# Causal attention with relative keys on eight cores: 64-row score matmuls become 128-row matmuls with zeros

## The chip, the cores and the metric

One Trainium2 chip, all eight cores, one batch element of eight on each core; the cores exchange nothing. The metric is the device time of the slowest core in microseconds (us), as the median of several runs.

## The reference, cut to what matters

Per core: x is 2048 x 1024. A pre-norm attention layer with 16 heads of depth d = 64, causal, with relative keys and values, and then a pre-norm mixture of 8 experts with the best expert alone.

```
x = x + attn(layernorm(x));  x = x + moe(layernorm(x))

q, k, v = split(x @ w_attn)                       # 16 heads, d = 64
rel = tril(t - s)
att = q k^T / sqrt(d) + q . embk[rel]             # scores + relative keys
y   = softmax(causal(att)) v + softmax(...) . embv[rel]
out = y @ w_proj

expert = argmax(softmax(x @ Wr));  out = max_prob * (relu(x W1[expert]) W2[expert])
```

The score product and the relative-key product both contract over d = 64.

## The kernel before, in words

There are three stages on each core. First, layernorm, transposes and the q, k, v projections (`stage1`, PE lines L865, L884, L889). Then the attention over 16 query tiles of 128 rows and 16 heads, 256 units v = 16 i + h in the order of tile i and head h. Last, routing, the scatter of rows by expert, and 15 steps of the feed-forward layers (L1011, L989).

The attention's order is written out by hand in `attention_order` and every engine walks the same list, `stage2`. At step n it has, in this order: the score matmuls of head n in chunks of 512 keys ("qk", L909), the relative-key matmuls of head n + 10 ("r", L904, at most 1024 distances, two chunks), the exponential of head n - 1 on ScalarE ("exp", L612), the transposes of the probabilities of head n - 2 in groups of up to eight ("t", L865), and the products of a transposed group with v ("av", L925); then the relative values of head n - 8 ("yrel", L933). VectorE adds scores and relative keys and keeps the minimum of the negated sum (L732); VectorE and ScalarE share the copies of the transposed probabilities (L651), two to one. ScalarE copies the relative-key products to bf16 (L601).

The skew by distance is done through DRAM by the SyncE queue (SP), for two heads at a time: write the relative-key products ("rw", L494), read them back skewed ("rd", L504), write the probabilities skewed ("pw", L513), and read them back transposed ("bt", L522, two transposing DMAs). SP runs these in the order of the list and waits in that order. Once for each tile it also loads the residual rows ("xl", L529) and stores them after the projection ("xst", L533); a tile's output projection is L948, 16 matmuls of 512 columns, issued at step 16 i + 25.

In memory, two heads lie on the 128 partitions of one column block of q and of k: the even head on partitions 0 to 63, the odd one on 64 to 127. `qT` and `kT` take 64 partitions; the key table `ekr_sb` is there twice, once for each half. The scores have two PSUM banks, the relative keys two others. GpSimd (POOL) issues weight loads and is without work through the attention. `xt_sb` holds two tiles of the residual, in turns.

Of the kernel before, what the change touches and what calls it, by code (L numbers as in the profile page):

```python
# [8 lines left out]
F32 = mybir.dt.float32  # L9
# [7 lines left out]
T = 2048  # L17
C = 1024
# [118 lines left out]
def build():  # L137
# [57 lines left out]
    with ExitStack() as gctx:  # L195
# [6 lines left out]
        upper_sb = E(nc.sbuf_tensor("upper_sb", [128, 128], BF16))  # L202
        onesm_sb = E(nc.sbuf_tensor("onesm_sb", [128, 128], BF16))
        crow_sb = E(nc.sbuf_tensor("crow_sb", [128, NCROW], F32))
# [3 lines left out]
        wr_sb = E(nc.sbuf_tensor("wr_sb", [128, 64], BF16))  # L208
        ekr_sb = E(nc.sbuf_tensor("ekr_sb", [128, ND], BF16))
        evf_sb = E(nc.sbuf_tensor("evf_sb", [128, 64], F32))  # L210
        st_sb = E(nc.sbuf_tensor("st_sb", [128, 64], F32))
# [4 lines left out]
        lg_sb = E(nc.sbuf_tensor("lg_sb", [128, 128], F32))  # L216
        xt_sb = E(nc.sbuf_tensor("xt_sb", [128, 2 * C], F32))

# [19 lines left out]
        s_rd = [sem(f"s_rd{k}") for k in range(3)]  # L238
        s_tab = sem("s_tab")
        s_exp = sem("s_exp")  # L240
        s_pw = [sem(f"s_pw{k}") for k in range(4)]
# [32 lines left out]
        with ExitStack() as actx:  # L274
            A = actx.enter_context
            q_sb = A(nc.sbuf_tensor("q_sb", [128, NT * XW], BF16))
            pt_sb = A(nc.sbuf_tensor("pt_sb", [128, 3 * 1024], BF16))
            neg_sb = A(nc.sbuf_tensor("neg_sb", [128, 128], BF16))
            evr_sb = A(nc.sbuf_tensor("evr_sb", [128, 8 * 64], BF16))
            gap_sb = A(nc.sbuf_tensor("gap_sb", [128, 128], BF16))  # L280
            k_sb = A(nc.sbuf_tensor("k_sb", [128, 8 * T], BF16))
            v_sb = A(nc.sbuf_tensor("v_sb", [128, 16 * C], BF16))
            with ExitStack() as p1:
                B = p1.enter_context
                xnT = B(nc.sbuf_tensor("xnT", [128, 2 * 8 * 512], BF16))
                wqkv_sb = B(nc.sbuf_tensor("wqkv_sb", [128, 8 * 3072], BF16))
                xn_sb = B(nc.sbuf_tensor("xn_sb", [128, 2 * C], BF16))
# [12 lines left out]
            ps_s = [A(nc.psum_tensor(f"ps_s{k}", [128, 512], F32)) for k in range(4)]  # L300
            ps_t = [A(nc.psum_tensor(f"ps_t{k}", [128, 1024], BF16)) for k in range(2)]
            ps_y = [A(nc.psum_tensor(f"ps_y{k}", [128, 512], F32)) for k in range(2)]

        with ExitStack() as fctx:
            A = fctx.enter_context
            hT_sb = A(nc.sbuf_tensor("hT_sb", [128, 2 * 4096], BF16))
            xg_sb = A(nc.sbuf_tensor("xg_sb", [128, 3 * 2 * C], F32))

            w_sb = A(nc.sbuf_tensor("w_sb", [128, 2 * 32768], BF16))
            ohx_sb = A(nc.sbuf_tensor("ohx_sb", [40, NB * 128], BF16))  # L310
            bias_sb = A(nc.sbuf_tensor("bias_sb", [40, C], BF16))
            b1_sb = A(nc.sbuf_tensor("b1_sb", [128, 2 * 16], F32))
            xb_sb = A(nc.sbuf_tensor("xb_sb", [128, 3 * 2 * C], BF16))
# [3 lines left out]
            oh_sb = A(nc.sbuf_tensor("oh_sb", [128, 128], BF16))  # L317
            r16_sb = A(nc.sbuf_tensor("r16_sb", [128, 5 * 16], F32))
# [4 lines left out]
            widx_sb = A(nc.sbuf_tensor("widx_sb", [128, NB], U32))  # L323

        steps = [(n % 2) * NA + n // 2 for n in range(NB)]
# [5 lines left out]

        def xt(i):
            return xt_sb[:, (i % 2) * C:(i % 2 + 1) * C]

# [130 lines left out]
        def sync_prog(sp):  # L465
# [15 lines left out]
            for kind, u, b in stage2:  # L481
# [43 lines left out]
                elif kind == "xl":  # L525
                    if i >= 2:
                        sp.wait_ge(s_spill[i % 2], 16 * (i // 2))
                        sp.wait_ge(s_xn2, i - 1)
                    sp.dma_start(out=xt(i), in_=x_in[i * 128:(i + 1) * 128, :]).then_inc(s_xq[i % 2], 16)  # L529
                elif kind == "xst":  # L530
                    bank_done(sp, ("proj", i, 0))
                    bank_done(sp, ("proj", i, 1))
                    sp.dma_start(out=x_spill[i * 128:(i + 1) * 128, :], in_=xt(i)).then_inc(s_spill[i % 2], 16)  # L533

# [119 lines left out]
        def vector_prog(dve):  # L654
# [37 lines left out]
            for kind, g, p in stage1:  # L692
                if kind == "xtr" and g + 1 < NT:
                    norm_tile(g + 1)
                    if g == 3:
                        dve.wait_ge(s_const, NCONST)
                        dve.tensor_scalar(ekr_sb[:], ekr32, ekr32[:, 0:1], None, ALU.subtract).then_inc(s_tab, 1)
                        dve.tensor_tensor(evr_sb[:].rearrange("p (n d) -> p n d", d=64),
                                          evr32.rearrange("p (n d) -> p n d", d=64), ev_last, ALU.subtract).then_inc(s_tab, 1)
                elif kind == "v":  # L700
                    k = bank_ready(dve, (kind, g, p))
                    o = (4 * g + p // 2) * C + (p % 2) * 512
                    if g == 0 and p == 0:
                        dve.wait_ge(s_tab, 2)

# [7 lines left out]
            for kind, u, b in stage2:  # L713
                if kind == "qk":
# [3 lines left out]
                    if b == 0:  # L718
# [3 lines left out]
                        else:  # L722
                            dve.wait_ge(s_tab, 3)
                    else:
# [25 lines left out]
                elif kind == "proj":  # L750
                    x = xt(u)
                    dve.wait_ge(s_xq[u % 2], 16 * (u // 2 + 1))
# [7 lines left out]
                elif kind == "norm":  # L760
                    o = (u % 2) * 32
                    dve.wait_ge(s_rs, 2 * (NT + u) + 2)
                    dve.tensor_scalar(xn2(u), xt(u), st_sb[:, o + 13:o + 14], st_sb[:, o + 15:o + 16],
                                      ALU.subtract, ALU.mult).then_inc(s_xn2, 1)
# [84 lines left out]
        def tensor_prog(pe):  # L849
# [47 lines left out]
            pe.wait_ge(s_tab, 2)  # L897
            for kind, u, b in stage2:
                if kind == "r":
                    nd = distances(u // 16)  # L900
                    a, e = chunks(nd)[b]
                    half = 64 * (u % 2)
                    k = bank_free(("r", u, b))
                    pe.matmul(ps_s[k][:, 0:e - a], qT(u), ekr_sb[half:half + 64, ND - nd + a:ND - nd + e],  # L904
                              start=True, stop=True).then_inc(s_full[k], 1)
                elif kind == "qk":
                    a, e = key_chunks(u)[b]
                    k = bank_free(("qk", u, b))
                    pe.matmul(ps_s[k][:, 0:e - a], qT(u), kT(u, a, e), start=True, stop=True).then_inc(s_full[k], 1)  # L909
                elif kind == "t":  # L910
# [54 lines left out]
            pe.wait_ge(s_rt, 6)  # L965
            pe.matmul(ps_rank[:, 0:128], upper_sb[:], oh_sb[:], start=True, stop=False, skip_group_check=True)
            for d in range(1, 17):
                ins = pe.matmul(ps_rank[:, d * 8:136], onesm_sb[:], oh_sb[:, 0:(17 - d) * 8],
# [51 lines left out]
        def gpsimd_prog(gp):  # L1020
# [177 lines left out]
```

## Time and profile before

| what | value |
| --- | --- |
| timed runs | 2198.93, 2184.93 and 2196.49 us; median 2196.49 us |
| profiled execution | its own time is given as its span alone: 2192.9 us, on the slowest core (core 1); the eight cores 2110.6 to 2192.9 us |
| busy in it: PE, ACT, DVE, POOL | 1700.7, 826.3, 746.2, 239.8 us (78%, 38%, 34%, 11%) |
| mean granted TensorE clock on core 1 | 0.698 of full |

The span is from the first to the last instruction of the core. Busy shares are means over the three stages, which have different limits, so each stage is read for itself. The granted clock is the share of 2.4 GHz that TensorE was given; it has two levels here, 1.0 and 0.5, and other figures are means over time.

### The profile page before, as it was taken

To read this page: it belongs to the slowest core of one execution; us is meant where nothing else is said; L and a number is where in the kernel's file an instruction comes from. 1 tells how busy PE (TensorE), PEld (TensorE's weight loads), DVE (VectorE), ACT (ScalarE), POOL (GpSimd) and SP (SyncE) were. 2 spreads that over 40 slices of the span, in tenths; PEclk is the share of its full clock that TensorE was granted. 3 is DMA by queue.
4 is the path that set the end of the run, shared out by engine and by line. 5 is a ranking of instruction groups with operands and counts; after the bars stand their busy time and mean duration, and the time that the engine had idled before them with its cause. 6 is when DMAs were issued, how large, how long until landed. Compare 5 with 4: busy or idle time off the path is not lost.

```text
span 2192.9 us, 36813 instructions; the slowest of 8 cores (2110.6 to 2192.9 us)
## 1 busy us (share of the span) xinstructions
PE 1700.7 (78%) x11533; PEld 933.1 (43%) x11533; DVE 746.2 (34%) x1913; ACT 826.3 (38%) x1506; POOL 239.8 (11%) x266
## 2 busy tenths in 40 slices
PE   1999467899988999989898889812098709888897
PEld 0444123444444444445454445511065406555553
DVE  3221233454554555555555655612000100000011
ACT  1332245566664555555554645410022102121210
POOL 5000000000000000000000000003123403333331
PEclk9999555555565555555555655665599959989998
DMA  9217457999999999988687776593969999268630
GB/s 183 68 55 246 81 131 175 215 230 235 266 253 248 229 218 228 197 181 205 177 178 177 187 177 167 143 177 114 181 100 177 186 181 200 67 97 143 106 71 22
DMA packets 406875, 365.72 MB, mean 167 GB/s; under 512 B 282559, under 2 KB 323663, under 8 KB 398498
## 3 DMA queue, kind: packets, MB, share of 16 engines
q1 hardware_dynamic: 373682, 265.60, 52.4%
q0 software_dynamic: 33008, 97.77, 23.5%
q8 instruction: 102, 1.67, 0.4%
q14 instruction: 83, 0.68, 0.1%
HBM read 358.84 MB, written 151.79 MB: 233 GB/s over the span
## 4 chain that ended last, share of the span: by engine, by line
PE 64%; issue 8%; DMA 7%; another core or an unknown queue 6%; SPq 6%; ACT 4%; DVE 4%; POOL 1%; DVEq 0%; ACTq 0%; POOLq 0%
PE ps_s L1011 11%; PE ps_s L909 9%; PE ps_t L865 9%; PE ps_s L889 5%; PE ps_s L904 5%; PE ps_y L989 5%; PE ps_t L989 5%; SPq L522 5%; PE ps_y L925 4%; PE ps_s L948 4%; PE ps_y L933 3%; PE ps_s L884 3%; DMA bm<-p_sb 2%; DVE s_sb L732 2%
## 5 line engine op out<-in xcount | busy, mean ns | idle before, releaser
L601 ACT CAST prv_sb<-ps_s 128x512 bf16<-128x512 f32 (+3 forms) x448 | 240.1, 540 | 436.3 <-PE ps_s L904 378.1
L1011 PE MATMUL ps_s<-xb_sb,w_sb 128*128 128x256 bf16 x1920 | 248.7, 291 | 195.1 <-DMA xb_sb<-xs 140.9
L909 PE MATMUL ps_s<-k_sb,q_sb 64*128 64x512 bf16 (+3 forms) x640 | 314.6, 510 | 31.6 <-DVE mx_sb L732 30.1
L612 ACT ACTIVATE p_sb<-s_sb,mx_sb 128x128 bf16<-128x128 f32 (+15 forms) x256 | 308.3, 1204 | 74.4 <-DMA bm<-p_sb 40.9
L865 PEld LDWEIGHTS ps_t<-eye_sb,p_sb 128*128 128x128 bf16 x2176 | 191.0, 131 | 312.7 <-issue 312.7
L732 DVE CUSTOM_DVE_ANT_0 s_sb<-ps_s,rel_sb,mx_sb 128x512 f32<-128x512 f32 (+3 forms) x384 | 249.5, 650 | 206.3 <-PE ps_s L909 186.3
L865 PE MATMUL ps_t<-eye_sb,p_sb 128*128 128x128 bf16 x2176 | 282.6, 295 | 46.6 <-ACT p_sb L612 45.2
L640 ACT ACTIVATE hT_sb<-ps_s,b_sb 128x256 bf16<-128x256 f32 x240 | 99.0, 472 | 547.2 <-PE ps_s L1011 430.2
L1011 PEld LDWEIGHTS ps_s<-xb_sb,w_sb 128*128 128x128 bf16 x1920 | 196.3, 104 | 246.7 <-issue 213.8
L904 PE MATMUL ps_s<-ekr_sb,q_sb 64*128 64x512 bf16 (+3 forms) x448 | 245.0, 548 | 17.3 <-ACT prv_sb L601 16.2
L925 PE MATMUL ps_y<-v_sb,pt_sb 128*128 128x64 bf16 x2176 | 182.5, 236 | 52.1 <-ACT pt_sb L651 38.5
L732 DVE CUSTOM_DVE_ANT_0 s_sb<-ps_s,rel_sb 128x512 f32<-128x512 f32 (+3 forms) x256 | 163.6, 639 | 160.9 <-ACT p_sb L612 74.7
L845 DVE SCALAR_TENSOR_TENSOR xg_sb<-ps_t,meta_sb,xg_sb 128x512 f32<-128x512 f32 x30 | 22.5, 751 | 535.5 <-PE ps_t L991 493.6
L925 PEld LDWEIGHTS ps_y<-v_sb,pt_sb 128*128 128x128 bf16 x2176 | 153.6, 130 | 63.8 <-issue 62.9
L651 DVE COPY pt_sb<-ps_t 128x1024 bf16<-128x1024 bf16 (+7 forms) x256 | 136.7, 534 | 89.0 <-PE ps_t L865 61.7
L933 PE MATMUL ps_y<-evr_sb,bt_sb 128*128 128x64 bf16 x1600 | 125.0, 234 | 51.4 <-DMA bt_sb<-bm 51.3
L933 PEld LDWEIGHTS ps_y<-evr_sb,bt_sb 128*128 128x128 bf16 x1600 | 88.9, 122 | 142.0 <-issue 138.6
L1059 POOL DMA_DIRECT2D w_sb<-w x4 | 2.1, 544 | 1196.3 <-PE ps_s L909 1196.3
L889 PE MATMUL ps_s<-xnT,wqkv_sb 128*128 128x512 bf16 x512 | 114.3, 383 | 7.7 <-ACT xnT L582 7.7
L989 PE MATMUL ps_y<-w_sb,hT_sb 128*128 128x512 bf16 x480 | 108.8, 380 | 0.0
L989 PE MATMUL ps_t<-w_sb,hT_sb 128*128 128x512 bf16 x480 | 108.7, 379 | 0.0
L948 PE MATMUL ps_s<-wproj_sb,yT_sb 128*128 128x512 bf16 x256 | 88.1, 521 | 25.9 <-ACT yT_sb L620 25.9
(123 smaller groups left out, 1220.8 us busy)
## 6 DMA issues: line engine op xcount, KB each, us to landing
rs<-prv_sb SPq DMA_DIRECT2D x72, 512.0 KB, 3.5
rel_sb<-rs SPq DMA_DIRECT2D x64, 576.0 KB, 5.1
bm<-p_sb SPq DMA_DIRECT2D x64, 576.0 KB, 5.4
xt_sb<-x SPq DMA_DIRECT2D x32, 512.0 KB, 4.9
x_spill<-xt_sb SPq DMA_DIRECT2D x16, 512.0 KB, 4.8
w_sb<-w POOLq DMA_DIRECT2D x8, 1024.0 KB, 29.4
xs<-fill_sb SPq DMA_DIRECT2D x30, 260.0 KB, 4.8
wqkv_sb<-w_attn POOLq DMA_DIRECT2D x24, 256.0 KB, 22.1
```

What stands on the lines that cost most here:

```text
L601: act.copy(prv(u, a, e), ps_s[k][:, 0:e - a]).then_inc(s_free[k], 1)
L612: act.activation(pw(u, 0, n), s_sb[:, u % 2 * T:u % 2 * T + n], AF.Exp, bias=neg_max(u, last), scale=-1.0, accum_out=sums(u)).then_inc(s_e ...
L732: dve.tensor_tensor_reduce(s_sb[:, u % 2 * T + a:u % 2 * T + e], ps_s[k][:, 0:e - a], bias, -1.0, 3.0e38 if b == 0 else neg_max(u, b - 1), ...
L865: ins = pe.transpose(ps_t[k][:, cb * 128:(cb + 1) * 128], src[:, cb * 128:(cb + 1) * 128], eye_sb[:])
L889: ins = pe.matmul(ps_s[k][:], wqkv_sb[:, wcol:wcol + 128], xnT[:, xcol:xcol + 512], start=(kk == 0), stop=(kk == 7))
L904: pe.matmul(ps_s[k][:, 0:e - a], qT(u), ekr_sb[half:half + 64, ND - nd + a:ND - nd + e], start=True, stop=True).then_inc(s_full[k], 1)
L909: pe.matmul(ps_s[k][:, 0:e - a], qT(u), kT(u, a, e), start=True, stop=True).then_inc(s_full[k], 1)
L925: ins = pe.matmul(ps_y[h // 8][:, (h % 8) * 64:(h % 8 + 1) * 64], pt_sb[:, o + j * 128:o + (j + 1) * 128], v_sb[:, col:col + 64], start=(o ...
L933: ins = pe.matmul(ps_y[h // 8][:, (h % 8) * 64:(h % 8 + 1) * 64], bt(u)[:, j * 128:(j + 1) * 128], evr_sb[:, (8 - nt + j) * 64:(9 - nt + j ...
L948: ins = pe.matmul(ps_s[k][:], yT_sb[:, kk * 128:(kk + 1) * 128], wproj_sb[:, kk * C + dc * 512:kk * C + (dc + 1) * 512], start=(kk == 0), ...
L989: pe.matmul(ps_o[2 * half + dc], hT(n, m)[:, half * 128:(half + 1) * 128], w2(q, m, m + 1)[:, dc * 512:(dc + 1) * 512], start=(m == 0), st ...
L1011: ins = pe.matmul(ps_s[m // 2 % 4][:, m % 2 * 256:m % 2 * 256 + 256], w1(q, kk, kk + 1)[:, m * 128:(m + 1) * 128], xb(n)[:, kk * 256:(kk + ...
```

## The change

The score matmuls and the relative-key matmuls contract over all 128 partitions. For the scores, GpSimd copies each head's 64 rows of q into a buffer of zeros, `qz_sb`: eight heads at a time, two copies (even heads, odd heads), two such groups in turns; the matmul takes this block and both heads' keys. For the relative keys, the matmul takes q of both heads and a key table that is there twice, side by side, each time with zeros in the other half.

To make room, `xt_sb` holds one tile in the attention (a second one, `xt1_sb`, lives in the first stage alone), so that the load of a tile's residual waits for the store and the normalization of the tile before; some buffers move; and the ones that the routing uses are written at the end of the attention, with a semaphore of their own.

```diff
-        ekr_sb = E(nc.sbuf_tensor("ekr_sb", [128, ND], BF16))
+        ekr_sb = E(nc.sbuf_tensor("ekr_sb", [128, 2 * ND], BF16))
-        xt_sb = E(nc.sbuf_tensor("xt_sb", [128, 2 * C], F32))
+        xt_sb = E(nc.sbuf_tensor("xt_sb", [128, C], F32))
+            qz_sb = A(nc.sbuf_tensor("qz_sb", [128, 2 * C], BF16))
...
-        def qT(v):
+        def q_pair(v):
             i, h = divmod(v, 16)
-            return q_sb[64 * (h % 2):64 * (h % 2) + 64, i * XW + h // 2 * 128:i * XW + (h // 2 + 1) * 128]
-        def kT(v, a, b):
+            return q_sb[:, i * XW + h // 2 * 128:i * XW + (h // 2 + 1) * 128]
+        def q_alone(v):
+            o = (v // 8 % 2) * C + v % 8 * 128
+            return qz_sb[:, o:o + 128]
+        def k_pair(v, a, b):
             h = v % 16
-            return k_sb[64 * (h % 2):64 * (h % 2) + 64, h // 2 * T + a:h // 2 * T + b]
+            return k_sb[:, h // 2 * T + a:h // 2 * T + b]
...
                 elif kind == "xl":
-                    if i >= 2:
-                        sp.wait_ge(s_spill[i % 2], 16 * (i // 2))
-                        sp.wait_ge(s_xn2, i - 1)
+                    if i >= 1:
+                        sp.wait_ge(s_spill[(i - 1) % 2], 16 * ((i - 1) // 2 + 1))
+                        sp.wait_ge(s_xn2, i)
...
-            dve.memset(onesm_sb[:], 1.0).then_inc(s_ms, 1)
+            dve.memset(ekr_sb[:], 0.0).then_inc(s_ms, 1)
-            dve.memset(gap_sb[:], 0.0).then_inc(s_ms, 1)
+            dve.memset(qz_sb[:], 0.0).then_inc(s_ms, 1)
...
-                        dve.tensor_scalar(ekr_sb[:], ekr32, ekr32[:, 0:1], None, ALU.subtract).then_inc(s_tab, 1)
+                        for half in range(2):
+                            rows = slice(64 * half, 64 * half + 64)
+                            dve.tensor_scalar(ekr_sb[rows, half * ND:(half + 1) * ND], ekr32[rows, :], ekr32[rows, 0:1], None,
+                                              ALU.subtract).then_inc(s_tab, 1)
...
             bank_done(dve, ("lg", NT - 1))
+            dve.memset(onesm_sb[:], 1.0).then_inc(s_ones, 1)
...
-                    half = 64 * (u % 2)
+                    o = (u % 2) * ND + ND - nd
-                    pe.matmul(ps_s[k][:, 0:e - a], qT(u), ekr_sb[half:half + 64, ND - nd + a:ND - nd + e],
+                    pe.matmul(ps_s[k][:, 0:e - a], q_pair(u), ekr_sb[:, o + a:o + e],
...
-                    pe.matmul(ps_s[k][:, 0:e - a], qT(u), kT(u, a, e), start=True, stop=True).then_inc(s_full[k], 1)
+                    if u % 8 == 0 and b == 0:
+                        pe.wait_ge(s_qz, 2 * (u // 8 + 1))
+                    pe.matmul(ps_s[k][:, 0:e - a], q_alone(u), k_pair(u, a, e), start=True, stop=True).then_inc(s_full[k], 1)
...
+            for g in range(NV // 8):
+                i = g // 2
+                if g >= 2:
+                    v = 8 * (g - 1) - 1
+                    bank_ready(gp, ("qk", v, len(key_chunks(v)) - 1))
+                for half in range(2):
+                    rows = slice(64 * half, 64 * half + 64)
+                    o = i * XW + g % 2 * 512
+                    gp.tensor_copy(qz_sb[rows, g % 2 * C:(g % 2 + 1) * C].rearrange("r (p e t) -> r p e t", e=2, t=128)[:, :, half, :],
+                                   q_sb[rows, o:o + 512].rearrange("r (p t) -> r p t", t=128)).then_inc(s_qz, 1)
```

## Rows read from the trace of the kernel before

**Rows 1.** The page: granted clock and DMA share in 40 slices of the span.

```profile
PEclk9999555555565555555555655665599959989998
DMA  9217457999999999988687776593969999268630
```

**Rows 2.** Busy time by stage: stretch, length, each engine, granted clock, DMA share, GB/s.

```profile
60.00:227.00 167.00, 164.13 (x825) 76.61 (x822) 44.72 (x73) 55.63 (x95) 0.00 (x0) 1.00 0.36 115
...
299.00:441.00 142.00, 109.75 (x729) 54.54 (x729) 60.55 (x181) 76.49 (x193) 0.00 (x0) 0.57 0.81 188
441.00:627.00 186.00, 173.34 (x1229) 88.83 (x1230) 94.78 (x257) 115.78 (x221) 0.00 (x0) 0.56 1.11 243
627.00:703.00 76.00, 63.94 (x522) 34.07 (x521) 39.22 (x111) 44.04 (x76) 0.00 (x0) 0.63 1.11 259
703.00:1391.00 688.00, 619.61 (x4579) 333.56 (x4577) 386.87 (x1015) 374.91 (x542) 0.00 (x0) 0.56 0.81 193
1391.00:1436.00 45.00, 37.96 (x379) 24.55 (x380) 28.08 (x67) 22.02 (x24) 2.12 (x4) 0.70 0.60 120
...
1589.00:2193.00 604.00, 479.03 (x2940) 291.91 (x2940) 45.04 (x60) 99.00 (x240) 175.58 (x175) 0.89 0.67 123
```

**Rows 3.** Waits in 703 to 1391: who waited for whom, us in total, times, longest.

```profile
ACT prv_sb L601 <- PE ps_s L904: 267.4, 105, 7.2
DVE s_sb L732 <- PE ps_s L909: 174.7, 213, 1.9
...
PE ps_y L925 <- ACT pt_sb L651: 30.4, 37, 2.1
```

**Rows 4.** Stretches of 2 us around one tile's projection, columns as in Rows 2.

```profile
622.00:624.00 2.00, 2.00 (x20) 1.07 (x18) 0.52 (x1) 2.00 (x4) 0.00 (x0) 0.50 1.24 279
...
628.00:630.00 2.00, 2.00 (x7) 0.67 (x5) 0.00 (x0) 0.00 (x0) 0.00 (x0) 0.50 1.08 244
...
632.00:634.00 2.00, 2.00 (x23) 0.95 (x20) 1.35 (x3) 0.94 (x2) 0.00 (x0) 1.00 1.11 309
...
650.00:652.00 2.00, 0.15 (x1) 0.00 (x0) 0.40 (x2) 0.69 (x1) 0.00 (x0) 0.91 1.21 335
```

**Rows 5.** The timeline of PE within one head: start, us to the end, instruction.

```profile
1093.07 0.47 PE L925 MATMUL ps_y<-v_sb,pt_sb 128*128 128x64 bf16 x5
1093.48 0.60 PE L909 MATMUL ps_s<-k_sb,q_sb 64*128 64x512 bf16 x1
1093.88 0.63 PE L904 MATMUL ps_s<-ekr_sb,q_sb 64*128 64x512 bf16 x1
1094.44 0.72 PE L865 MATMUL ps_t<-eye_sb,p_sb 128*128 128x128 bf16 x5
1094.95 0.64 PE L925 MATMUL ps_y<-v_sb,pt_sb 128*128 128x64 bf16 x8
1095.52 0.71 PE L909 MATMUL ps_s<-k_sb,q_sb 64*128 64x512 bf16 x2
```

**Rows 6.** Groups by line and form, 1284 to 1391: what a late head costs.

```profile
L732 DVE CUSTOM_DVE_ANT_0 s_sb<-ps_s,rel_sb,mx_sb 128x512 f32<-128x512 f32 x42 | 31.5, 750 | 24.7 <-PE ps_s L909 22.5 <-DVE mx_sb L732 2.1
...
L651 DVE COPY pt_sb<-ps_t 128x1024 bf16<-128x1024 bf16 x16 | 11.0, 690 | 6.8 <-PE ps_t L865 6.7
...
L732 DVE DVE_READ_ACCUMULATOR2_ANT mx_sb<- 128x1 f32 x64 | 5.3, 83 | 0.0
```

**Rows 7.** Waits of the SP queue: in 627 to 703, then in 703 to 1391.

```profile
SPq L508 <- ACT p_sb L612: 2.6, 1, 2.6
...
SPq L508 <- ACT p_sb L612: 185.3, 56, 10.4
```

**Rows 8.** The first transpose of PE; the nearest rows for the added copies and memsets.

```profile
33.73 1.86 PE L865 MATMUL ps_t<-eye_sb,xn_sb 128*128 128x128 bf16 x16 [33.73 <-DMA bt_sb<-b]
...
L1044 POOL CAST btab_sb<-bt_sb 8x1024 bf16<-8x1024 f32 x1 | 1.0, 1027 | 10.5 <-DMA bt_sb<-b 10.5
...
L712 DVE MEMSET rel_sb<- 128x2304 bf16 x1 | 2.0, 1978 | 0.4 <-issue 0.4
```

More of the change, by code:

```diff
@@ L202, in build @@
         upper_sb = E(nc.sbuf_tensor("upper_sb", [128, 128], BF16))
-        onesm_sb = E(nc.sbuf_tensor("onesm_sb", [128, 128], BF16))
         crow_sb = E(nc.sbuf_tensor("crow_sb", [128, NCROW], F32))
@@ L208, in build @@
         wr_sb = E(nc.sbuf_tensor("wr_sb", [128, 64], BF16))
-        ekr_sb = E(nc.sbuf_tensor("ekr_sb", [128, ND], BF16))
-        evf_sb = E(nc.sbuf_tensor("evf_sb", [128, 64], F32))
+        ekr_sb = E(nc.sbuf_tensor("ekr_sb", [128, 2 * ND], BF16))
         st_sb = E(nc.sbuf_tensor("st_sb", [128, 64], F32))
@@ L239, in build @@
         s_tab = sem("s_tab")
+        s_qz = sem("s_qz")
+        s_ones = sem("s_ones")
         s_exp = sem("s_exp")
@@ L286, in build @@
                 wqkv_sb = B(nc.sbuf_tensor("wqkv_sb", [128, 8 * 3072], BF16))
+                xt1_sb = B(nc.sbuf_tensor("xt1_sb", [128, C], F32))
+                neg_sb = B(nc.sbuf_tensor("neg_sb", [128, 128], BF16))
+                evf_sb = B(nc.sbuf_tensor("evf_sb", [128, 64], F32))
                 xn_sb = B(nc.sbuf_tensor("xn_sb", [128, 2 * C], BF16))
@@ L317, in build @@
             oh_sb = A(nc.sbuf_tensor("oh_sb", [128, 128], BF16))
+            A(nc.sbuf_tensor("gap_sb", [128, 32], BF16))
+            w_sb = A(nc.sbuf_tensor("w_sb", [128, 2 * 32768], BF16))
+            ohx_sb = A(nc.sbuf_tensor("ohx_sb", [40, NB * 128], BF16))
+            xb_sb = A(nc.sbuf_tensor("xb_sb", [128, 3 * 2 * C], BF16))
             r16_sb = A(nc.sbuf_tensor("r16_sb", [128, 5 * 16], F32))
@@ L323, in build @@
             widx_sb = A(nc.sbuf_tensor("widx_sb", [128, NB], U32))
+            onesm_sb = A(nc.sbuf_tensor("onesm_sb", [128, 128], BF16))
         steps = [(n % 2) * NA + n // 2 for n in range(NB)]
@@ L330, in build, with xt @@
         q_i = q_sb[:].bitcast(I32).tensor
-        def xt(i):
-            return xt_sb[:, (i % 2) * C:(i % 2 + 1) * C]
+        def xt(t):
+            return xt_sb[:] if t % 2 == 0 else xt1_sb[:]
         def xn(i):
@@ L525, in sync_prog @@
                 elif kind == "xl":
-                    if i >= 2:
-                        sp.wait_ge(s_spill[i % 2], 16 * (i // 2))
-                        sp.wait_ge(s_xn2, i - 1)
-                    sp.dma_start(out=xt(i), in_=x_in[i * 128:(i + 1) * 128, :]).then_inc(s_xq[i % 2], 16)
+                    if i >= 1:
+                        sp.wait_ge(s_spill[(i - 1) % 2], 16 * ((i - 1) // 2 + 1))
+                        sp.wait_ge(s_xn2, i)
+                    sp.dma_start(out=xt_sb[:], in_=x_in[i * 128:(i + 1) * 128, :]).then_inc(s_xq[i % 2], 16)
                 elif kind == "xst":
@@ L532, in sync_prog @@
                     bank_done(sp, ("proj", i, 1))
-                    sp.dma_start(out=x_spill[i * 128:(i + 1) * 128, :], in_=xt(i)).then_inc(s_spill[i % 2], 16)
+                    sp.dma_start(out=x_spill[i * 128:(i + 1) * 128, :], in_=xt_sb[:]).then_inc(s_spill[i % 2], 16)
             sp.wait_ge(s_rt, 1)
@@ L696, in vector_prog @@
                         dve.wait_ge(s_const, NCONST)
-                        dve.tensor_scalar(ekr_sb[:], ekr32, ekr32[:, 0:1], None, ALU.subtract).then_inc(s_tab, 1)
+                        dve.wait_ge(s_ms, N_MS)
+                        for half in range(2):
+                            rows = slice(64 * half, 64 * half + 64)
+                            dve.tensor_scalar(ekr_sb[rows, half * ND:(half + 1) * ND], ekr32[rows, :], ekr32[rows, 0:1], None,
+                                              ALU.subtract).then_inc(s_tab, 1)
                         dve.tensor_tensor(evr_sb[:].rearrange("p (n d) -> p n d", d=64),
@@ L703, in vector_prog @@
                     if g == 0 and p == 0:
-                        dve.wait_ge(s_tab, 2)
+                        dve.wait_ge(s_tab, 3)
                     dve.tensor_tensor(v_sb[:, o:o + 512].rearrange("p (h d) -> p h d", d=64),
@@ L722, in vector_prog @@
                         else:
-                            dve.wait_ge(s_tab, 3)
+                            dve.wait_ge(s_tab, 4)
                     else:
@@ L750, in vector_prog @@
                 elif kind == "proj":
-                    x = xt(u)
+                    x = xt_sb[:]
                     dve.wait_ge(s_xq[u % 2], 16 * (u // 2 + 1))
@@ L762, in vector_prog @@
                     dve.wait_ge(s_rs, 2 * (NT + u) + 2)
-                    dve.tensor_scalar(xn2(u), xt(u), st_sb[:, o + 13:o + 14], st_sb[:, o + 15:o + 16],
+                    dve.tensor_scalar(xn2(u), xt_sb[:], st_sb[:, o + 13:o + 14], st_sb[:, o + 15:o + 16],
                                       ALU.subtract, ALU.mult).then_inc(s_xn2, 1)
@@ L896, in tensor_prog @@
                 bank_done(pe, ("v", 3, p))
-            pe.wait_ge(s_tab, 2)
+            pe.wait_ge(s_tab, 3)
             for kind, u, b in stage2:
@@ L966, in tensor_prog @@
             pe.matmul(ps_rank[:, 0:128], upper_sb[:], oh_sb[:], start=True, stop=False, skip_group_check=True)
+            pe.wait_ge(s_ones, 1)
             for d in range(1, 17):
```

5 lines of the change are left out of this document (removed).

## The prediction

> **What bounds the kernel now.** I read the page first, then a table of busy time by stage, then the waits of the longest stage, and last the order of instructions on PE inside one head.
>
> The page [rows 1] shows the clock at 0.9 or more in the first slices and in the last third, and at 0.5 to 0.6 throughout the attention. The table by stage [rows 2] says what that costs. Its borders 299, 441, 627, 703 and 1391 are starts of tile projections, so the stretches hold 48, 48, 16 and 112 heads. In 703 to 1391, 688 us, PE is busy 619.6 us (90%), VectorE 387, ScalarE 375, and the clock is 0.56. That is 6.14 us for each head. In this stretch the others wait for PE [rows 3]: ScalarE 267 us for the relative keys, VectorE 175 us for the scores; PE's longest wait is 30 us in total. So PE sets the pace there.
>
> Earlier it is less clear. In 441 to 627 PE is busy 173 of 186 us, but the DMA share is 1.11 (the packets' times overlap, so it can pass 1) with 243 GB/s. In 627 to 703, 16 heads, PE is busy 64 of 76 us, the DMA share is 1.11 with 259 GB/s, and the SP queue waited 2.6 us in all for the probabilities, against 185 us over the 688 us behind it [rows 7]: here DMA and its queue set the pace. In 299 to 441 no engine is full; the chain of transfers and waits is the bound. The first stage (60 to 227) has full clock and is PE's; the expert stage from 1589 on the change doesn't touch.
>
> **Why the clock is low.** At 622 to 624 PE is busy without a break and is granted 0.50 [rows 4]. Its mix there holds the 64-row matmuls. At 628 to 630 it runs nothing but a projection, 128-row matmuls, and soon the clock is 1.00; it is still up in the usual mix at 632 and falls only as PE runs empty at 650 to 652. The first stage, 128-row matmuls and transposes, is at 1.00 throughout [rows 2]. So the busy share alone doesn't explain the level; the rows that a matmul uses do fit it. I take it that 128-row scores and relative keys count as the projections do, zeros or not.
>
> By the Trainium skill, "TensorE: Matmul & The Clock Gate", Part 1, the clock follows from how busy PE has lately been, and a PE without idle gaps is at full clock. By that rule the stretch at 622 should have had it, so the trace doesn't agree, and padding a busy PE would change nothing in the clock: the time would then be that of rival A.
>
> **What is removed on PE.** Two things. First, gaps at each turn between 64-row and 128-row matmuls [rows 5]. From a score matmul to the relative one behind it (both 64 rows, 512 columns) is 0.40 us, from the relative one to the first transpose 0.56 us; 512 columns at 1.2 GHz are 0.427 us, so this turn costs 0.13 us. Eight "av" matmuls up to the next score matmul take 0.57 us, five take 0.41: 0.053 us each, and 0.145 us for the turn back. A head of a late tile has two transposed groups, hence six turns: yrel to qk, r to t twice, av to qk twice, qk to yrel. Six by 0.135 is 0.81 us. Against it stand 0.40 instead of 0.427 us, 0.027 us for each of some 5.5 score and relative chunks: 0.15. Net 0.66 us a head, 74 us of PE's 620 over 112 heads. Second, the clock. The 546 us left, at 0.56 of the clock, are 306 us at full clock.
>
> So in 703 to 1391 PE would come down to about 306 us if it is always granted full clock, below VectorE's 387 and ScalarE's 375. What is late next is the question.
>
> **The next bound there.** DMA moved 193 GB/s by 688 us, 132.8 MB, 1.19 MB a head. At the 259 GB/s of the stretch that DMA bounds, this takes 513 us, 4.6 us a head. VectorE is level with that only in the last tiles [rows 6]: four chunks of 0.750 and four reads of 0.083 are 3.33 us, two thirds of two copies at 0.690 are 0.92 us, 4.25 us a head before the work for the tile. The ends for this stretch are thus 513 us (DMA as full as it ever was) and 614 us (only the 74 us of gaps go). I take 555: 441 to 627, the row nearest to a stretch with PE and DMA both near full, moved 243 of 259 GB/s, 6.6% short, so 513 becomes 547, and each of seven tiles keeps some 1 us in which PE waits around the projection. That saves 133 us.
>
> **The other stretches.** 441 to 627: PE has slack, DMA goes from 243 to 259 GB/s at best, 186 becomes 175: minus 11 (0 to minus 15). 627 to 703: nothing. 299 to 441: PE is busy 110 of 142 and not the bound alone; minus 6 (0 to minus 15), the size of its gaps: 48 heads with two turns of 0.135 are 13 us, half of it on the path. 1391 to 1436, without relative keys: PE 38 of 45, VectorE 28; I take 38, minus 7 (minus 3 to minus 12). The first and the last stage: nothing.
>
> **What is added.** GpSimd's 64 copies: 64 x 512 elements each. The nearest row is its cast with 1024 elements on each partition, 1.03 us [rows 8], so 0.5 to 1.0 us a copy, 1 to 2 us a group. A group may start when the last score matmul of the group two before has ended, and is needed eight heads later, 37 us at 4.6 us a head. It is hidden by that, and POOL is idle there; if cover were gone, 30 groups by 2 us would be 60 us. PE's wait for the copies stands ahead of the first score chunk in every eight heads, with all of PE behind it; it should find the copies done. VectorE's two wide memsets: 2304 columns took 1.98 us, so 2048 take 1.76 each, some 3 us more before the first normalization. PE's first transpose waits until 33.7 us for constants, which hides them [rows 8]. The subtraction in two halves adds 0.8 us in a stage where VectorE is busy 45 of 167 us. SP's "xl" now waits for the store and the normalization of the tile before, which are 12 heads older in the list, so at 55 us distance it waits for nothing; if it did, every skew transfer would stand behind it. The ones for the routing: 0.2 us on the path.
>
> **Sum.** Minus 133, 11, 6 and 7: 157 us; plus 0.2. From the profiled span of 2192.9 us this gives 2036. The median of the runs is 3.6 us above that span, so 2040 us.
>
> **Rivals.** A: the clock stays where it is, since half of the rows hold zeros or since what counts is something else. The gaps go all the same: 74 us in 703 to 1391, with 441 to 627 held by DMA and 299 to 441 and the tail giving some 5: 2196.5 - 79 = 2118. For it speaks that no row shows a zero-padded matmul; against it, rows 4. The Trainium skill, "TensorE: Matmul & The Clock Gate", Part 4, says that transposes don't count as PE work for the clock. Here they are a quarter to a third of the columns, so by that the clock could stay low too; the first stage, where they stand between projections, can't tell.
>
> B: the gaps aren't due to the rows, but to the turn from one operand to another, and stay; the clock stays as well. Then only the dearer chunk remains: 0.027 us by 5.5 chunks by 112 heads is 17 us, and 96 earlier heads with three chunks give 8: slower, 2196.5 + 25 = 2221. It decides if the step from score to relative key goes from 0.40 to 0.43 us while relative key to transpose stays at 0.56. Against it: the steps from transpose to av, another operand too, show no gap [rows 5].
>
> C: nothing changes, because the transfers bound the 688 us after all: 2196. Against it, PE at 90%, 193 GB/s, and SP's waits.
>
> **How the numbers follow.** Forecast 0.80, A 0.11, B 0.04, C 0.05. The forecast's own range is 1990 (DMA's 513 us and the better ends: 42 + 4 + 9 + 5 us less; rounded up, as not all will be met) to 2090 (the 688 us end at 600). To hold 8 in 10 with room for A, I give 1985 to 2120. A measurement of this kernel tells about 1% from no change. Faster by over 1%: forecast and A, 0.91; within 1%: C and a little of B, 0.05; slower 0.04.
>
> **What would show it.** A granted clock above 0.85 in most of the attention from the eighth tile on; from relative key to transpose 0.43 us at half clock or 0.22 at full; 16 heads of the eighth to eleventh tile in 75 to 79 us instead of 86 to 103; PE waiting for VectorE and ScalarE where now they wait for PE; DMA near 240 GB/s in the former 688 us; the expert stage as long as before. Wrong: PE waits for the copies (then POOL is the new bound), a clock of still 0.56 (rival A or B), or an SP queue that waits at "xl".

## The result, and the profile after

The changed kernel takes 2068.66 us (2068.23 to 2080.93), against 2196.49: the ratio is 0.9461, 95% interval 0.9408 to 0.9515. Forecast were 2040 us, so the change brought 128 us where 157 were expected. The profiled execution has a span of 2067.1 us, 125.8 less than before, again with core 1 the slowest; the sums below go by these two spans. Ratios are of fast executions, and since the profiled ones of before_copies and after_act_queue were slow, their rows in the table of experiments are means over cores 0 to 3, which weren't held up.

The page after, clock and DMA share in 40 slices (before: [rows 1]):

```profile
PEclk9999756777887888888988998655799779899998
DMA  9218447999999999999999998858789997259610
```

The attention was at 0.5 to 0.6. Now its first two slices are still at that, and from 362 to 1292 us it is at 0.7 to 0.9. The DMA row is at 9 from 362 to 1240 us, where before it fell to 8, 7 and 6 in the later half.

The table by stage after, on core 1, columns as in [rows 2]; the borders up to 1271 are again starts of the same tile projections, and each row answers to one of before:

```profile
298.00:434.00 136.00, 89.23 (x730) 50.45 (x731) 59.72 (x181) 76.62 (x193) 7.31 (x12) 0.73 0.86 196
434.00:622.00 188.00, 123.66 (x1228) 77.20 (x1227) 92.93 (x257) 113.06 (x220) 7.32 (x12) 0.81 1.15 240
622.00:701.00 79.00, 50.35 (x521) 32.62 (x519) 39.02 (x111) 43.99 (x76) 2.44 (x4) 0.79 1.15 233
701.00:1271.00 570.00, 393.61 (x4579) 267.40 (x4579) 371.30 (x1015) 369.32 (x542) 15.85 (x26) 0.87 1.09 236
1271.00:1313.00 42.00, 31.25 (x378) 23.12 (x379) 27.84 (x69) 21.89 (x23) 2.13 (x4) 0.81 0.69 139
...
1468.00:2067.00 599.00, 485.21 (x2939) 293.97 (x2937) 45.03 (x60) 98.57 (x240) 175.59 (x175) 0.88 0.66 124
```

The 112 late heads went from 688 to 570 us; that is 118 of the 126 us. PE is busy 394 us there where it was 620, and the clock is 0.87. Sixteen heads of the eighth to eleventh tile take 76, 80, 75 and 83 us, where they took 86 to 103. Everything else moved by 6 us or less: 142 to 136, 186 to 188, 76 to 79, 45 to 42, 604 to 599.

PE's order inside a late head after: start, us to the end, instruction. The first four are at full clock, the last two at half.

```profile
1105.34 0.34 PE L941 MATMUL ps_y<-v_sb,pt_sb 128*128 128x64 bf16 x6
1105.57 0.38 PE L925 MATMUL ps_s<-k_sb,qz_sb 128*128 128x512 bf16 x1
1105.79 0.38 PE L918 MATMUL ps_s<-ekr_sb,q_sb 128*128 128x512 bf16 x1
1106.00 0.50 PE L879 MATMUL ps_t<-eye_sb,p_sb 128*128 128x128 bf16 x6
...
1110.82 0.63 PE L918 MATMUL ps_s<-ekr_sb,q_sb 128*128 128x512 bf16 x1
1111.25 1.06 PE L879 MATMUL ps_t<-eye_sb,p_sb 128*128 128x128 bf16 x8
```

From relative key to transpose it is 0.43 us at half clock, where [rows 5] had 0.56, and 0.21 at full; 512 columns and no gap. The gap at the turn is gone.

PE's waits in 701 to 1271 (who waited for whom, us, times, longest):

```profile
PE ps_y L941 <- ACT pt_sb L660: 99.9, 37, 5.9
PE ps_s L925 <- DVE mx_sb L745: 28.4, 51, 0.9
PE ps_y L941 <- DVE pt_sb L660: 26.9, 38, 2.6
...
PE ps_s L925 <- POOL qz_sb L1082: 2.3, 5, 0.8
```

PE now waits for the others, above all for ScalarE's copies of the transposed probabilities: 99.9 us, against 30.4 in [rows 3]. For GpSimd's copies of q it waits 2.3 us. Those take 0.61 us each:

```profile
L1082 POOL COPY qz_sb<-q_sb 64x512 bf16<-64x512 bf16 x64 | 39.0, 609 | 950.3 <-PE ps_s L925 948.4
```

Why ScalarE is late is seen in the timeline. One such wait, of 4.32 us:

```profile
829.03 3.22 SPq L531 DMA_TRANSPOSE bt_sb<-bm  x1
832.57 1.21 SPq L503 DMA_DIRECT2D rs<-prv_sb  x1
...
838.95 0.59 ACT L610 CAST prv_sb<-ps_s 128x512 bf16<-128x512 f32 x1 [2.31 <-DMA rs<-prv_sb]
839.43 1.47 ACT L621 ACTIVATE p_sb<-s_sb,mx_sb 128x1408 bf16<-128x1408 f32 x1
...
840.90 1.00 ACT L660 COPY pt_sb<-ps_t 128x1024 bf16<-128x1024 bf16 x1
...
842.04 0.58 PE L941 MATMUL ps_y<-v_sb,pt_sb 128*128 128x64 bf16 x8 [4.32 <-ACT pt_sb L660]
```

SP is held by a transposing read until 832.25 and issues the write of relative keys only then. ScalarE wants to copy new relative keys into the buffer that this write has still to read, and waits 2.31 us for it, until 838.95; behind that stand the exponential and then the copy that PE needs. So a late transfer reaches PE through ScalarE's order.

### The profile page after: what moved, and what is told of

The parts are those of the page before. It is cut to its first block, busy times and chain, and to the rows that moved or that the text cites. A ratio compares the mean times of both kernels' runs of the same rounds, so it can differ in the third digit from the quotient of the medians.

```text
span 2067.1 us, 36945 instructions; the slowest of 8 cores (1971.5 to 2067.1 us)
## 1 busy us (share of the span) xinstructions
PE 1390.7 (67%) x11533; PEld 851.6 (41%) x11533; DVE 731.8 (35%) x1915; ACT 817.2 (40%) x1506; POOL 278.9 (13%) x330
## 4 chain that ended last, share of the span: by engine, by line
PE 45%; SPq 17%; DMA 13%; issue 9%; another core or an unknown queue 6%; DVE 4%; ACT 4%; POOL 1%; DVEq 0%; ACTq 0%; POOLq 0%
SPq L531 13%; PE ps_s L1028 12%; PE ps_s L903 5%; PE ps_y L1006 5%; PE ps_t L1006 5%; DMA bm<-p_sb 4%; DMA rs<-prv_sb 4%; DMA bt_sb<-bm 3%; PE ps_s L964 3%; PE ps_t L879 3%; PE ps_s L925 3%; PE ps_s L898 3%; DVE s_sb L745 2%; PE ps_y L941 2%
## 5 line engine op out<-in xcount | busy, mean ns | idle before, releaser
L1028 PE MATMUL ps_s<-xb_sb,w_sb 128*128 128x256 bf16 x1920 | 255.2, 295 | 182.5 <-DMA xb_sb<-xs 132.5
L925 PE MATMUL ps_s<-k_sb,qz_sb 128*128 128x512 bf16 (+3 forms) x640 | 251.4, 400 | 54.9 <-DVE mx_sb L745 48.9
L879 PE MATMUL ps_t<-eye_sb,p_sb 128*128 128x128 bf16 x2176 | 216.7, 243 | 97.4 <-ACT p_sb L621 95.1
L879 PEld LDWEIGHTS ps_t<-eye_sb,p_sb 128*128 128x128 bf16 x2176 | 168.9, 110 | 218.3 <-issue 185.3
L941 PE MATMUL ps_y<-v_sb,pt_sb 128*128 128x64 bf16 x2176 | 144.3, 206 | 151.2 <-ACT pt_sb L660 117.0
L918 PE MATMUL ps_s<-ekr_sb,q_sb 128*128 128x512 bf16 (+3 forms) x448 | 188.8, 422 | 36.2 <-ACT prv_sb L610 34.7
L941 PEld LDWEIGHTS ps_y<-v_sb,pt_sb 128*128 128x128 bf16 x2176 | 112.7, 107 | 174.9 <-issue 172.1
L1082 POOL COPY qz_sb<-q_sb 64x512 bf16<-64x512 bf16 x64 | 39.0, 609 | 950.3 <-PE ps_s L925 948.4
L949 PE MATMUL ps_y<-evr_sb,bt_sb 128*128 128x64 bf16 x1600 | 102.5, 208 | 54.1 <-DMA bt_sb<-bm 53.9
L660 ACT COPY pt_sb<-ps_t 128x1024 bf16<-128x1024 bf16 (+7 forms) x128 | 97.1, 758 | 6.0 <-PE ps_t L879 5.9
```

The lines of the kernel that those rows point to most:

```text
L660: copy(pt_sb[:, (n % 3) * 1024:(n % 3) * 1024 + w], ps_t[k][:, 0:w]).then_inc(s_tfree[k], 1)
L879: ins = pe.transpose(ps_t[k][:, cb * 128:(cb + 1) * 128], src[:, cb * 128:(cb + 1) * 128], eye_sb[:])
L925: pe.matmul(ps_s[k][:, 0:e - a], q_alone(u), k_pair(u, a, e), start=True, stop=True).then_inc(s_full[k], 1)
L941: ins = pe.matmul(ps_y[h // 8][:, (h % 8) * 64:(h % 8 + 1) * 64], pt_sb[:, o + j * 128:o + (j + 1) * 128], v_sb[:, col:col + 64], start=(o ...
L949: ins = pe.matmul(ps_y[h // 8][:, (h % 8) * 64:(h % 8 + 1) * 64], bt(u)[:, j * 128:(j + 1) * 128], evr_sb[:, (8 - nt + j) * 64:(9 - nt + j ...
L1028: ins = pe.matmul(ps_s[m // 2 % 4][:, m % 2 * 256:m % 2 * 256 + 256], w1(q, kk, kk + 1)[:, m * 128:(m + 1) * 128], xb(n)[:, kk * 256:(kk + ...
```

## The experiments

Each kernel was timed beside the kernel before on its chip, so the ratios are to be compared, most of all within one group that ran together: r_only to before_copies, before_turns to after_act_queue, and the last four. For each profiled run, the table has the time from the start of one tile projection to that of another, as the mean over the eight cores (found by the starts of the projection's first matmul on each core), and the clock in the late stretch. The changed kernel stands there twice, from two executions: 185 and 569 us, and 180 and 561 us. So differences of up to 5 us in the middle heads and of up to 8 us in the late ones aren't read as effects.

| kernel | ratio, 95% interval | 48 middle heads, us | 112 late heads, us | clock, late |
| --- | --- | --- | --- | --- |
| before | 1 | 185 | 683 | 0.57 |
| changed | 0.9461 (0.9408 to 0.9515) | 185 | 569 | 0.88 |
| r_only | 0.9691 (0.9607 to 0.9776) | 184 | 621 | 0.76 |
| qk_only | 0.9573 (0.9468 to 0.9677) | 187 | 602 | 0.80 |
| no_zeros | 0.9416 (0.9333 to 0.9499) | 182 | 564 | 0.89 |
| before_copies | 0.9997 (0.9948 to 1.0047) | 185 | 685 | 0.57 |
| before_turns | 1.0486 (1.0403 to 1.0569) | 189 | 768 | 0.57 |
| after_half_bt | 0.9167 (0.9083 to 0.9251) | 168 | 534 | 0.91 |
| before_half_bt | 1.0006 (0.9952 to 1.0059) | 177 | 682 | 0.58 |
| after_act_queue | 0.9541 (0.9408 to 0.9674) | 189 | 587 | 0.87 |
| after_again | 0.9370 (0.9294 to 0.9446) | 180 | 561 | 0.89 |
| after_dve_copy | 0.9297 (0.9222 to 0.9371) | 177 | 527 | 0.92 |
| after_dve_half_bt | 0.8843 (0.8784 to 0.8903) | 163 | 477 | 0.97 |
| after_av_later | 0.9292 (0.9207 to 0.9377) | 180 | 523 | 0.92 |

### One half of the change at a time

r_only keeps the scores at 64 rows, without the copies of q:

```diff
-                    pe.matmul(ps_s[k][:, 0:e - a], q_alone(u), k_pair(u, a, e), start=True, stop=True).then_inc(s_full[k], 1)
+                    pe.matmul(ps_s[k][:, 0:e - a], qT(u), kT(u, a, e), start=True, stop=True).then_inc(s_full[k], 1)
```

> Only the relative keys use all 128 rows; the scores keep 64 rows and there are no copies of q. Theory 1 (more 128-row work lets the clock rise, and a gap goes with each turn between 64 and 128 rows): a late head still has six turns, so the gaps stay (0.13 us each), but the clock of the 112 late heads rises to between 0.56 and 0.87, about 0.65 to 0.75; time between the two kernels, 2100 to 2150 us. Rival 1 (the clock is a side effect and the gaps are the gain): six turns as before, so 2185 to 2200 us. The clock of the late heads and the step from score to relative key (0.40 us before, over 0.5 with a turn) tell them apart.

qk_only keeps the relative keys at 64 rows:

```diff
-                    pe.matmul(ps_s[k][:, 0:e - a], q_pair(u), ekr_sb[:, o + a:o + e],
+                    rows = slice(64 * (u % 2), 64 * (u % 2) + 64)
+                    pe.matmul(ps_s[k][:, 0:e - a], qT(u), ekr_sb[rows, o + a:o + e],
```

> Only the scores use all 128 rows, with the copies of q; the relative keys keep 64 rows. Theory 1: four turns of 0.13 us remain in a late head instead of six, more columns with 128 rows than in the kernel with relative keys alone, so a higher clock in the late heads, 0.70 to 0.85; 2080 to 2120 us. Rival 1 (gaps alone): a third of 90 us of gaps goes, about 2170 us, clock still near 0.56.

PE's order in r_only, at half clock:

```profile
1062.01 0.60 PE L931 MATMUL ps_s<-k_sb,q_sb 64*128 64x512 bf16 x1
1062.54 0.61 PE L926 MATMUL ps_s<-ekr_sb,q_sb 128*128 128x512 bf16 x1
1062.95 0.69 PE L887 MATMUL ps_t<-eye_sb,p_sb 128*128 128x128 bf16 x5
```

The gap has moved to where the turn is now: from score to relative key it takes 0.53 us instead of 0.40, from relative key to transpose 0.41 instead of 0.56. Both kernels' late stretch by itself (columns as in [rows 2]), r_only and then qk_only:

```profile
694.00:1314.00 620.00, 507.98 (x4581) 298.32 (x4582) 380.67 (x1015) 372.50 (x544) 0.00 (x0) 0.76 0.92 217
...
697.00:1304.00 607.00, 454.45 (x4500) 279.70 (x4577) 376.92 (x1015) 372.51 (x542) 15.85 (x26) 0.78 0.95 221
```

r_only has as many turns as before and yet 62 us less in the late stretch (683 to 621, by the table), with the clock at 0.76. So the clock is a gain of its own, and Rival 1 (the gaps alone) falls. With four turns and more 128-row columns qk_only gives 81 us, the whole change 114, at clocks of 0.80 and 0.88. The 64 rows in before_copies, from the same group as r_only and qk_only, stood at 685 us and 0.57.

The Trainium skill, "TensorEngine Tiling (Array Packing)", Key Properties, says that changing the tiling mode drains TensorE. The runs agree with it as far as they show it: 0.10 to 0.16 us at half clock at each place read where the number of rows changes (0.53 and 0.56 us, against 0.40 to 0.43 without a turn). The drain itself is in no trace.

### Zeros, and the copies

no_zeros has the shapes of the changed kernel, but gives both heads to the scores and fills the key table in both halves, and drops the copies:

```diff
-                    pe.matmul(ps_s[k][:, 0:e - a], q_alone(u), k_pair(u, a, e), start=True, stop=True).then_inc(s_full[k], 1)
+                    pe.matmul(ps_s[k][:, 0:e - a], q_pair(u), k_pair(u, a, e), start=True, stop=True).then_inc(s_full[k], 1)
```

> As the changed kernel in every shape, but no operand holds zeros in half of its rows: the scores take q and k of both heads, the relative keys a table that is full in both halves, and there are no copies of q on GpSimd and no wait for them. It leaves out the separation of the two heads, so it computes sums over both. Theory 1 (what counts is how many rows a matmul uses, not what they hold; the copies are hidden): the same time as the changed kernel, 2058 to 2080 us, clock of the late heads 0.85 to 0.89. Rival 2 (zeros count less, or the copies hold VectorE or PE up): over 15 us faster than 2069, with a higher clock or a busier PE.

before_copies adds the copies, into a buffer that no one reads, and PE's wait for them, to the kernel before:

```diff
+                    gp.tensor_copy(qz_sb[rows, :].rearrange("r (p t) -> r p t", t=128),
+                                   q_sb[rows, o:o + 512].rearrange("r (p t) -> r p t", t=128)).then_inc(s_qz, 1)
...
+                    if u % 8 == 0 and b == 0:
+                        pe.wait_ge(s_qz, 2 * (u // 8 + 1))
```

> The kernel before with the 64 copies of q on GpSimd, to a buffer that nobody reads, and with PE's wait for them; no matmul is changed. Theory 1 (copies hidden): 2185 to 2207 us, the same. Rival 2 (GpSimd's copies hold VectorE up at their common memory, or PE waits for them): slower, by up to the 39 us that 64 copies of 0.61 us take, 2210 to 2235 us.

The late stretch of no_zeros on its slowest core (columns as in [rows 2]):

```profile
699.00:1273.00 574.00, 391.38 (x4581) 264.48 (x4582) 371.28 (x1015) 368.69 (x543) 0.00 (x0) 0.88 1.07 235
```

As the mean over the cores the clock in the late stretch is 0.89 without zeros and 0.88 with them: for the clock it counted that the rows were used, not what they held. The time of no_zeros, 0.9416, overlaps the changed kernel's interval; whether it is a few us better, this doesn't tell. The copies cost nothing that can be measured: 0.9997.

### Fewer turns, by another order

before_turns is the kernel before with both first score chunks and both relative-key chunks of a step together:

```diff
         for c in range(4):
-            if c in keys:
-                order.append(("qk", n, c))
-            if c in ahead:
-                order.append(("r", n + R_AHEAD, c))
+            for cc in {0: (0, 1), 2: (2,), 3: (3,)}.get(c, ()):
+                if cc in keys:
+                    order.append(("qk", n, cc))
+            for cc in (0, 1) if c == 0 else ():
+                if cc in ahead:
+                    order.append(("r", n + R_AHEAD, cc))
```

> The kernel before, 64 rows everywhere, with another order on PE: both first score chunks and both relative-key chunks of a step stand together, so a late head has four turns between 64 and 128 rows instead of six and a middle head two instead of four. Theory 1 (each turn costs 0.13 us of PE where PE is the bound): 112 late heads lose two turns, 30 us; the middle ones are held by DMA and give 0 to 10; so 2155 to 2170 us, with the clock of the late heads at 0.56 to 0.60. Rival 3 (the gaps belong to the transposes or to the change of operand and not to rows): no change or slower by the bursts, 2190 to 2215 us.

It became slower, 1.0486, by more than either theory allowed. PE's three longest waits in its late stretch:

```profile
PE ps_y L927 <- ACT pt_sb L653: 69.2, 37, 2.9
PE ps_y L927 <- DVE pt_sb L653: 37.6, 55, 2.8
PE ps_s L911 <- DVE mx_sb L734: 26.4, 74, 0.6
```

These are 133 us, against 57 for the same three before: transposes now follow each other without scores between them, and PE stands waiting for their copies. As a test of the price of a turn by time this failed, since the order changed more than the turns; PE's busy time didn't fall either (613 us, 611 before, as the mean over the cores). Its timeline shows the gap all the same:

```profile
1110.05 1.05 PE L906 MATMUL ps_s<-ekr_sb,q_sb 64*128 64x512 bf16 x2
1111.03 1.04 PE L867 MATMUL ps_t<-eye_sb,p_sb 128*128 128x128 bf16 x8
```

From the first of two relative-key matmuls to the transposes it is 0.98 us. By the steps in [rows 5], 0.40 without a turn and 0.56 with one, that is one gap for two matmuls, at the turn.

### What bounds the attention now: transfers or order

after_half_bt and before_half_bt leave out half of each transposing read, so the relative values lack half of the distances (the buffer holds zeros there):

```diff
-                        sp.dma_start(out=bt(2 * u + hh)[:, 0:nd].rearrange("p (k t) -> p k t", t=128),
-                                     in_=bm[row:row + 128, 128 + ND - nd:128 + ND], transpose=True
+                        nh = max(1, nd // 256) * 128
+                        sp.dma_start(out=bt(2 * u + hh)[:, 0:nh].rearrange("p (k t) -> p k t", t=128),
+                                     in_=bm[row:row + 128, 128 + ND - nd:128 + ND - nd + nh], transpose=True
```

> The changed kernel with half of each transposing read of the skewed probabilities left out (the other half of the buffer is zero, so the relative values lack those distances); all else as it is. Theory 1 (after the change the transfers bound the attention): these reads are 251 of 620 us of DMA share in the late stretch, half of that goes, and the stretch shrinks from 570 to 470 to 510 us, where VectorE with 371 us and the chain of engines is next; with the middle heads 1950 to 1995 us in all. Rival 4 (VectorE, ScalarE or the waits among the engines bound it): 2055 to 2070 us.

> The kernel before with the same half of the transposing reads left out. Theory 1 (before, PE bounds the late heads and DMA only some of the middle ones): the stretch of the 112 late heads stays at 680 to 690 us, the middle ones give 5 to 15 us; 2175 to 2195 us. Rival 4 (transfers bound the late heads in the kernel before too): over 60 us faster, under 2135 us.

The late stretch of each on its slowest core, before_half_bt and then after_half_bt:

```profile
678.00:1365.00 687.00, 616.90 (x4579) 332.35 (x4577) 386.80 (x1015) 374.96 (x542) 0.00 (x0) 0.57 0.63 171
...
670.00:1199.00 529.00, 373.01 (x4581) 256.50 (x4579) 369.71 (x1015) 368.82 (x543) 15.85 (x26) 0.92 0.89 224
```

Before, the late heads didn't move (683 and 682) though the DMA share fell from 0.81 to 0.63: PE bound them. The middle ones went from 185 to 177, a little more than the scatter, so transfers had some part in them already. After, both moved: 185 to 168 and 569 to 534. So after the change the transfers are in the bound in both stretches. But 35 us stands where 60 to 100 were expected, and the DMA share fell to 0.89, so in the late stretch they are not the bound alone.

after_act_queue has ScalarE issue the writes of relative keys and of probabilities (the first five pairs' relative keys excepted), as SP did before, with the same waits:

```diff
-                elif kind == "pw":
-                    sp.wait_ge(s_exp, 2 * u + 2)
...
+                elif kind == "pw":
+                    act.wait_ge(s_exp, 2 * u + 2)
```

> The changed kernel with two of the four skew transfers, the writes of relative keys and of probabilities, issued by ScalarE instead of SP; the bytes are the same. Theory 1a (the bytes and packets on the DMA engines bound the late stretch): 2055 to 2085 us, the same within 1%. Rival 5 (SP's order is the bound: its transposing reads take 3 to 4.5 us each to issue, and the other transfers queue behind them): these two no longer stand behind them, so 2010 to 2045 us.

0.9541, no better, and the late stretch 587 against 564 on the same four cores of the changed kernel: Rival 5 isn't borne out. It isn't a clean refusal either, as the issues and their waits now stand in ScalarE's order, which is itself in the chain.

The last four ran together. after_again is the changed kernel; after_dve_copy gives all copies to VectorE, after_av_later leaves them and takes the products with v one group later, after_dve_half_bt is after_dve_copy with half of the transposing reads. The edits of after_dve_copy and of after_av_later:

```diff
-                elif kind == "t" and grp_no[u] % 3 == 2:
-                    copy_group(act, act.copy, u)
...
-                elif kind == "t" and grp_no[u] % 3 != 2:
+                elif kind == "t":
```

```diff
-                if pending:
-                    order.append(("av", pending, 0))
-                pending = (n - 2, c)
+                if len(pending) == 2:
+                    order.append(("av", pending.pop(0), 0))
+                pending.append((n - 2, c))
```

> The changed kernel itself, as the measure for the three that run beside it on the same chip: 0.941 to 0.952 of the kernel before, 569 us for the stretch of the 112 late heads, as the mean over the cores.

> The changed kernel with all copies of the transposed probabilities on VectorE (ScalarE made every third one). In the changed kernel PE waits 100 us of the late stretch for ScalarE's copies, which stand in ScalarE's order behind copies of relative keys that wait for DMA. Theory 6 (the coupling through ScalarE's order costs time beside the transfers): late stretch 535 to 560 us instead of 569, 2030 to 2060 us. Theory 1a (the transfers alone set the pace, and PE's waits show it only): late stretch 562 to 575 us, 2060 to 2080 us, the wait is only renamed. If VectorE with some 450 us busy becomes the bound: slower than 2080 us.

> The same, with half of each transposing read left out as before (those relative values are missing). With these reads halved the late stretch went from 569 to 534 us and stopped short of what DMA alone would give (about 455). Theory 6: the second bound at 534 is ScalarE's order with PE behind it; without its copies the stretch falls to 490 to 520 us. Rival (the second bound is VectorE, 371 us busy before and some 450 now, or the rest of the chain): 530 to 560 us.

> The changed kernel with the products with v one group later in PE's order, so that a copy by ScalarE or VectorE has one more group's time to end before PE asks for it. Theory 6: PE's wait for copies (127 us of the late stretch) shrinks by more than half, late stretch 535 to 560 us, 2030 to 2060 us. Theory 1a: 562 to 575 us in the late stretch, 2060 to 2080 us, and the wait turns up elsewhere.

The late stretch of each on its slowest core: after_again, after_dve_copy, after_av_later, after_dve_half_bt:

```profile
680.00:1232.00 552.00, 371.39 (x4501) 260.37 (x4577) 370.51 (x1015) 368.55 (x542) 15.85 (x26) 0.90 1.05 244
...
681.00:1202.00 521.00, 380.33 (x4582) 251.75 (x4581) 402.85 (x1089) 315.11 (x469) 15.90 (x26) 0.93 1.08 256
...
690.00:1219.00 529.00, 378.56 (x4579) 256.94 (x4578) 370.81 (x1015) 367.10 (x542) 15.85 (x26) 0.91 1.12 252
...
662.00:1140.00 478.00, 349.94 (x4501) 242.73 (x4579) 400.01 (x1089) 314.57 (x470) 15.91 (x26) 0.97 1.05 250
```

Within 1.2% the same bytes go through in 527 and 523 us instead of 561 (means over the cores; the ranges over the cores, 519 to 538 and 515 to 532 against 547 to 574, don't touch), at 252 to 256 GB/s. So PE's waits for copies, above all for those in ScalarE's order, cost 34 to 38 us beside the transfers. That is the way of Theory 6, at or beyond the far end of its range (535 to 560 us instead of 569), and both kernels are faster than the changed one in the stretch that they alter. Over the whole kernel that is 0.930 and 0.929 against 0.937; these intervals still overlap by a little. The SP queue, too, has less to wait for: in after_av_later

```profile
SPq L517 <- ACT p_sb L621: 13.6, 10, 3.2
```

for the probabilities, where after_again had 60.3. Transfers are a large part of what is left: with half of the transposing reads gone as well, it is 477 us, below the 490 to 520 that were expected. VectorE is busy 400 us of that.

## Why the prediction was right, and where it was off

**What bounds the kernel before.** Right for the late heads: before_half_bt leaves them at 682 us, so transfers weren't the bound there, and PE with 90% was.

**The clock.** Right: 0.87 on core 1 in the late heads, over the 0.85 that was named (their first 32 heads are at 0.82 and 0.83), and the cause (rows in use, zeros or not) is shown by r_only, qk_only and no_zeros. Rival A falls. PE is now busy 394 of 570 us, 69% instead of 90%, at a higher clock. The Trainium skill, "TensorE: Matmul & The Clock Gate", Part 1, ties the clock to how busy PE has been; here the clock rose as the busy share fell, and in before_turns, with 64 rows and PE busy 613 of 768 us (80%), it stayed at 0.57, so busy time alone didn't set it. Part 4 of the same page says that work in transpose mode doesn't count as PE being busy in the same way. No run here takes the transposes out of the mix, so that stays open.

**The gaps.** Right, in size and place: 0.43 and 0.21 us where 0.43 and 0.22 were forecast, and the gap went with the turn in r_only. Rival B falls.

**The next bound in the late heads.** Transfers were named rightly, but as the only bound, and the term was mis-sized: 555 us forecast, 570 measured, minus 118 instead of minus 133. The step that failed is the loss on top of the transfers: 6.6% off the rate of 259 GB/s, and 1 us a tile for PE's waits. That makes 239 GB/s over the stretch; it ran at 236, with 1.2% more bytes. The 6.6% came from a stretch whose DMA share, 1.11, was as high as that of the stretch with 259 GB/s, so it wasn't a loss of full transfers at all; that it came near is in part luck. What the step left out is a wait: PE for ScalarE's copies behind buffers that transfers hold, 30 us before and 100 after. With that wait taken away the bytes move at 252 to 256 GB/s, close to the 259 of the working.

**The middle heads.** Wrong by 13 us: 186 to 175 was forecast, on the ground that PE has slack there and DMA would go from 243 to 259 GB/s. It stayed at 240, 188 us on core 1 and 185 as the mean over the cores, before and after. PE was busy 173 of the 186 us, hardly slack; after, it is 124 of 188, and the time didn't move. after_half_bt shows that transfers have a part in this stretch (168). Its DMA share of 1.11 was as high as that of the next stretch, which the prediction itself took for full. The packets are smaller in the middle tiles (45.29 MB in 60525 packets, against 19.66 MB in 24865), which may be why their GB/s are lower; no run tests it. The share should have been taken as the measure, and the gain as nothing.

**The small terms.** 627 to 703: 0 forecast, plus 3 on core 1 (76 to 79). 299 to 441: minus 6, measured minus 6. The tail: minus 7 forecast, minus 3 measured, 45 to 42. The expert stage: 604 to 599 with no part of the change in it. On core 1 the parts are 118 + 6 + 3 + 5 - 2 - 3 = 127, and the stretches not in the table take 1 back. That is 30 us short of the 157: 15 in the late heads, 13 in the middle ones and 7 in the small terms, less the 5 of the expert stage, which were not in the working.

**What is added.** Right: nothing. The copies took 0.61 us, within 0.5 to 1.0; PE waited 2.3 us for them in the late heads; before_copies is at 0.9997. SP has no wait at "xl" in its trace. The first projection starts at 298 us, 299 before.

**Rival C** falls with the result. What stays open: how the time divides between transfers and ScalarE's order in the middle heads, where giving VectorE the copies brought 3 us (180 to 177), no more than the scatter, and a later product none.

## What to carry to other kernels

Where PE is full at half clock, look at the rows that its matmuls use before counting columns: filling a 64-row product up to 128 with zeros cost PE next to nothing here (0.43 instead of 0.40 us for 512 columns at half clock), took away some 0.13 us at each change of height and let the clock rise. Once PE is faster, the next bound is found stage by stage: take the DMA share, and not the bytes per second of a stretch with another mix, for how full the transfers are. And follow each wait through the in-order queues, since a wait that cost PE 30 us became one of 100 us, for an engine that was itself behind a buffer.

## What the runs showed of the hardware that wasn't expected

The transfers became dearer when they came closer together than before. In the late stretch of core 1 the DMA share was 0.81 over 688 us for 193 GB/s, that is 557 us of share for 133 MB; after, 1.09 over 570 us at 236 GB/s, 621 us for 134.5 MB: 10% more for each byte. That closeness alone does it isn't shown: after_av_later moved its bytes closer still, and as means over the cores they took 4.35 us of share for each MB, against 4.47 in the changed kernel and 4.07 before. The transposing reads are the dear ones: 22% of the bytes and 40% of the share there. And a transposing read holds SP's queue longer when the transfers are denser. The line's instructions before and after (min, median, max in ns):

```profile
L522 SPq DMA_TRANSPOSE bt_sb<-bm x256: 1078/1634/35778, 253.7 to 1481.7; - x128
```

```profile
L531 SPq DMA_TRANSPOSE bt_sb<-bm x256: 1077/2117/39870, 253.0 to 1360.5; - x128
```

The shortest are alike, 1.08 us; the median goes from 1.63 to 2.12 us, and the longest are 36 and 40 us, at the end of the attention, when the first expert's weights are loaded.
